# Attention scores in f32r row halves, with three banks of transposed scores and reordered turns

### What does this kernel compute?

```python
xn = _layernorm(x)                                 # x: 4 x 1024 tokens x 256
# attention: 16 heads of 16
q = _rope(split(xn @ Wq + bq)); k = _rope(split(xn @ Wk + bk)); v = split(xn @ Wv + bv)
scores = jnp.einsum('bhnd,bhmd->bhnm', q, k) / jnp.sqrt(jnp.float32(d))
weights = jax.nn.softmax(scores, axis=-1)
inter = jnp.einsum('bhnm,bhmd->bhnd', weights, v)
attn = merge(inter) @ Wo + bo
# experts: 8, each takes its 1024 best tokens
scores = jax.nn.softmax(xt @ Wr, axis=-1)
G, idx = jax.lax.top_k(scores.T, k)
h = gelu(xt[idx] @ W1 + b1); X_e = h @ W2 + b2
ffn = zeros.at[idx].add(G[..., None] * X_e)
return x + attn + ffn
```

### What was edited?

Queries and keys are kept as two f32r parts (high and rest) in place of three bf16 parts, so three products in place of six. A head's stack is 3 x 16 = 48 rows, and 50 with the two rows of maxima in place of three. Heads 0 and 1 of a group lie on partitions 0 to 63, heads 2 and 3 on 64 to 127, and the scores tiles take the heads in the order 2, 0, 3, 1. The transposed scores rotate over three PSUM banks in place of two; the weighted sum has one bank in place of two and is issued behind the unit's third transposed tile. The turned maxima take a place in the rotation of the three banks, the turned outputs a slot of the scores' two. Scores tiles are issued in halves between the transposed ones. The stacks are loaded in four pieces of six DMAs each (queries and keys by halves), at different times of a group, in place of 18 DMAs together. In the norm stage the third part's subtract on VectorE and the second part's cast on ScalarE are gone.

```diff
-TERMS = ((0, 0), (0, 1), (1, 0), (0, 2), (2, 0), (1, 1))
+TERMS = ((0, 0), (0, 1), (1, 0))
 SROWS = DH * len(TERMS)
-MROWS = 3
+MROWS = 2
+HP = 2
+ROWS = P // HP
+HEAD_OF = (2, 0, 3, 1)
...
-        self.qst = sb("qst", [P, 2, 2, HG, HALF], BF16)
-        self.kst = sb("kst", [P, 2, HG, 2, HALF], BF16)
+        self.qst = sb("qst", [P, 2, 2, HG // HP, HALF], F32R)
+        self.kst = sb("kst", [P, 2, HG // HP, 2, HALF], F32R)
...
+    PIECE = HP * len(TERMS)
+    EARLY = 3 * PIECE
+    Q0, K0, K1, Q1 = range(PIECE), range(PIECE, 2 * PIECE), range(2 * PIECE, 3 * PIECE), range(3 * PIECE, 4 * PIECE)
...
             def remainder(t, r, w):
                 dve.wait_ge(s_q1, t * 2 + (w + 1))
-                if not (isinstance(t, int) and t == 0):
-                    dve.wait_ge(s_q3, t * 2 + (w - 1))
-                dve.tensor_tensor(rest[:, w, :], qr[:, r % 2, w, :], parts[:, r % 2, w, 0, :], ALU.subtract).then_inc(s_r1, 1)
-
-            def third(t, r, w):
-                dve.wait_ge(s_q2, t * 2 + (w + 1))
-                dve.tensor_tensor(parts[:, r % 2, w, 2, :], rest[:, w, :], parts[:, r % 2, w, 1, :],
-                                  ALU.subtract).then_inc(s_q3, 1)
+                dve.tensor_tensor(parts[:, r % 2, w, 1, :], qr[:, r % 2, w, :], parts[:, r % 2, w, 0, :].bitcast(F32),
+                                  ALU.subtract).then_inc(s_q2, 1)
...
-    SB, TB, OB = 0, 4, 6
+    SB, TB, OB = 0, 4, 7
...
+    SLOTS = QT * HG + 2
+    M_AFTER = {(TURN_B + 1) * HG + HG - 1: 1, (TURN_A + 1) * HG + HG - 1: 0}
+    ITEMS = [item for n in range(UNITS * HG) for item in ([("max", M_AFTER[n])] if n in M_AFTER else []) + [("tile", n)]]
+    BANK = {item: n % 3 for n, item in enumerate(ITEMS)}
...
             def group(b, r):
                 g, par = b * 4 + r, r % 2
+                nb, nh = b + (r + 2) // 4, (r + 2) % 4
+                put_max(g, par, 1)
+                sp.wait_ge(st_ready, g * (UNITS * HG) + QT * HG)
+                stacks.load(sp, nb, nh, par, stacks.Q0)
+                sp.wait_ge(st_ready, g * (UNITS * HG) + (QT + QT // 2) * HG)
+                stacks.load(sp, nb, nh, par, stacks.K0)
                 put_max(g + 1, 1 - par, 0)
-
                 sp.wait_ge(st_ready, g * (UNITS * HG) + UNITS * HG)
-                stacks.load(sp, b + (r + 2) // 4, (r + 2) % 4, par)
-                put_max(g + 1, 1 - par, 1)
+                stacks.load(sp, nb, nh, par, stacks.K1)
+                stacks.load(sp, nb, nh, par, stacks.Q1)
...
-                    if not (isinstance(g, int) and n < 2):
-                        pe.wait_ge(exp_done, n - 1)
-                    pe.matmul(ps[:, TB + j % 2, :], kst[0:SROWS + MROWS, par, j, kt // 4, kt % 4 * P:(kt % 4 + 1) * P],
-                              qst[0:SROWS + MROWS, par, half, j, :],
+                    bank_free(pe, g, ("tile", u * HG + j), last)
+                    rows = slice(j // HP * ROWS, j // HP * ROWS + SROWS + MROWS)
+                    pe.matmul(ps[:, TB + BANK[("tile", u * HG + j)], :], kst[rows, par, j % HP, kt // 4, kt % 4 * P:(kt % 4 + 1) * P],
+                              qst[rows, par, half, j % HP, :],
                               start=True, stop=True).then_inc(st_ready, 1)
...
                 for half in range(2):
-                    last = pe.matmul(ps[:, SB + 2 * (s % 2) + half, :], qst[0:SROWS, par, qt // 4, j, qt % 4 * P:(qt % 4 + 1) * P],
-                                     kst[0:SROWS, par, j, half, :], start=True, stop=True)
-                last.then_inc(s_ready, 1)
+                    last = pe.matmul(ps[:, SB + 2 * (slot_of(s) % 2) + half, :], qst[rows, par, qt // 4, j % HP, qt % 4 * P:(qt % 4 + 1) * P],
+                                     kst[rows, par, j % HP, half, :], start=True, stop=True)
+                    if half == 1:
+                        last.then_inc(s_ready, 1)
+                    yield
...
                     next(ahead, None)
-                    for tile in tiles:
-                        scores(*tile)
+                    if u == TURN_B and not first:
+                        turn_outputs(g, 1, False)
+                    if u == TURN_A:
+                        turn_outputs(g + 1, 0, last)
+                    step(0)
                     next(ahead, None)
+                    step(1)
                     next(ahead, None)
+                    step(2)
                     outputs(g, par, turns, u)
-                    for _ in ahead:
-                        pass
-                    if u == 2 and not first:
-                        turn_outputs(g - 1, 1)
                     if u == TURN_B:
-                        if not first:
-
-                            pe.wait_ge(o_norm, g * 2)
-                        turn_max(g, 1)
-                    if u == QT + 2:
-                        turn_outputs(g, 0)
+                        bank_free(pe, g, ("max", 1), last)
+                        turn_max(g, 1, TB + BANK[("max", 1)])
                     if u == TURN_A and not last:
-                        pe.wait_ge(o_norm, g * 2 + 1)
-                        turn_max(g + 1, 0)
+                        bank_free(pe, g, ("max", 0), last)
+                        turn_max(g + 1, 0, TB + BANK[("max", 0)])
+                    next(ahead, None)
+                    step(3)
```

More of the change, by code:

```diff
@@ L116, in __init__, with load @@
         self.landed = [ctx.enter_context(nc.semaphore("in_stack0")), ctx.enter_context(nc.semaphore("in_stack1"))]
+        self.landed_late = [ctx.enter_context(nc.semaphore("in_late0")), ctx.enter_context(nc.semaphore("in_late1"))]
         self.qs_dram, self.ks_dram = qs_dram, ks_dram
-    LOADS = 3 * len(TERMS)
-    def load(self, sp, b, hg, par, which=range(LOADS)):
-        heads = slice(hg * HG, (hg + 1) * HG)
+    PIECE = HP * len(TERMS)
+    EARLY = 3 * PIECE
+    Q0, K0, K1, Q1 = range(PIECE), range(PIECE, 2 * PIECE), range(2 * PIECE, 3 * PIECE), range(3 * PIECE, 4 * PIECE)
+    def load(self, sp, b, hg, par, which):
         for n in which:
[L124 to L128, removed]
-            else:
-                sp.dma_start(self.qst[rows, par, piece, :, :],
-                             self.qs_dram[TERMS[r][0], b, piece, heads].rearrange("j r s -> r j s")).then_inc(self.landed[par], 16)
+            piece, r, hp = n // self.PIECE, n % self.PIECE // HP, n % HP
+            rows = slice(hp * ROWS + r * DH, hp * ROWS + (r + 1) * DH)
+            heads = slice(hg * HG + hp * (HG // HP), hg * HG + (hp + 1) * (HG // HP))
+            if piece == 1 or piece == 2:
+                sp.dma_start(self.kst[rows, par, :, piece - 1, :].bitcast(F32),
+                             self.ks_dram[TERMS[r][1], b, heads, :, (piece - 1) * HALF:piece * HALF].rearrange("j r s -> r j s"))\
+                    .then_inc(self.landed[par], 16)
+            elif piece == 0:
+                sp.dma_start(self.qst[rows, par, 0, :, :].bitcast(F32),
+                             self.qs_dram[TERMS[r][0], b, 0, heads].rearrange("j r s -> r j s")).then_inc(self.landed[par], 16)
+            else:
+                sp.dma_start(self.qst[rows, par, 1, :, :].bitcast(F32),
+                             self.qs_dram[TERMS[r][0], b, 1, heads].rearrange("j r s -> r j s")).then_inc(self.landed_late[par], 16)
     def load_values(self, sp, g, par):
@@ L227, in norm_stage @@
     at_least = sb("at_least", [P, CHUNK], BF16)
-    above, equal, run_a, run_e, fits = (work[:, n // 2, n % 2 * CHUNK:(n % 2 + 1) * CHUNK] for n in range(5))
+    above, equal, run_a, run_e, fits, slot_f = (work[:, n // 2, n % 2 * CHUNK:(n % 2 + 1) * CHUNK] for n in range(6))
     none = sb("none", [P, CHUNK])
-    slot_f = sb("slot_f", [P, CHUNK])
     counts = sb("counts", [P, 2], BF16)
@@ L279, in norm_stage @@
     s_q1 = sem("s_q1")
-    s_r1 = sem("s_r1")
     s_q2 = sem("s_q2")
-    s_q3 = sem("s_q3")
+    s_ones = sem("s_ones")
     s_qst = [sem("s_qst0"), sem("s_qst1")]
@@ L352, in store_parts @@
                     for w in range(2):
-                        sp.wait_ge(s_q3, b * 8 + (r * 2 + w + 1))
-                        sp.dma_start(q_blocks[q][b, n, w], parts[:, k, w, :, :]).then_inc(s_qst[k], 16)
+                        sp.wait_ge(s_q2, b * 8 + (r * 2 + w + 1))
+                        sp.dma_start(q_blocks[q][b, n, w], parts[:, k, w, :, :].bitcast(F32)).then_inc(s_qst[k], 16)
                     if last:
-                        stacks.load(sp, 0, 0, 0, range(5 * r, min(5 * r + 5, stacks.LOADS)))
+                        stacks.load(sp, 0, 0, 0, range(r * stacks.PIECE, (r + 1) * stacks.PIECE))
             with sp.Fori(0, B - 1) as b:
@@ L363, in _ @@
                 sp.wait_ge(s_qst[k], 2 * 2 * 16)
+            sp.wait_ge(s_ones, HP)
             store_parts(B - 1, True)
@@ L402, in _ @@
             pool.memset(stacks.values[:, :, :, :, DH], 1.0).then_inc(s_one, 1)
+            pool.wait_ge(s_one, 1)
+            for hp in range(HP):
```

(166 more changed lines are left out.)

61 lines of the change are left out of this document (23 added, 38 removed).

### What did one profiled run look like?

The page is one execution under the profiler, slowest core; times in us unless marked ns, Lnnn a source line. Parts: engine busy times, 40 slices in busy tenths (PEclk is TensorE's granted clock), DMA queues, the critical chain, the costliest instruction groups (busy, mean ns, idle before and its releaser), DMA issues. The chain is left out here.

```text
span 1489.8 us, 24488 instructions
## 1 busy us (share of the span) xinstructions
PE 1324.6 (89%) x7302; PEld 689.2 (46%) x7302; DVE 1102.0 (74%) x1619; ACT 779.5 (52%) x1335; POOL 502.3 (34%) x473
## 2 busy tenths in 40 slices
PE   5765636899999999999999999998789999999997
PEld 4543411222222222223222322222469889998897
DVE  6879996688888888888788888883366765577663
ACT  3613221477777777777777777777342342323320
POOL 2320006757666666600000000000244435444353
PEclk9878655899999999999999999999999999999999
DMA  5322356142454235421333133300562444434522
GB/s 171 113 39 93 106 138 110 33 73 58 68 82 73 63 61 86 73 35 23 50 43 42 16 50 50 42 9 1 165 217 45 104 111 92 88 73 102 114 29 29
DMA packets 109192, 110.69 MB, mean 74 GB/s; under 512 B 24017, under 2 KB 95452, under 8 KB 109152
## 3 DMA queue, kind: packets, MB, share of 16 engines
q1 hardware_dynamic: 86064, 88.53, 27.6%
q0 software_dynamic: 23088, 21.66, 8.9%
HBM read 67.00 MB, written 64.24 MB: 88 GB/s over the span
## 5 line engine op out<-in xcount | busy, mean ns | idle before, releaser
L1069 DVE TENSOR_REDUCE mx<-psum 128x1 f32<-128x1024 f32 x512 | 602.4, 1219 | 128.9 <-PE psum L931 127.6
L1043 ACT ACTIVATE pt<-psum 128x512 f32<-128x512 f32 x1024 | 568.0, 596 | 222.5 <-PE psum L919 217.9
L919 PE MATMUL psum<-qst,kst 99*128 99x512 bf16 x1024 | 338.0, 388 | 32.9 <-ACT pt L1043 20.0
L931 PE MATMUL psum<-kst,qst 96*128 96x512 bf16 x1024 | 277.0, 389 | 10.7 <-DVE mx L1069 6.8
L889 POOL DMA_INDIRECT slot_rows<-stage,where x256 | 250.6, 979 | 101.6 <-issue 68.8
L944 PE MATMUL psum<-pt,vgr 128*17 128x512 f32 x2048 | 272.9, 605 | 0.7 <-ACT pt L1043 0.7
L919 PEld LDWEIGHTS psum<-qst,kst 99*128 99x128 bf16 x1024 | 86.1, 97 | 382.4 <-ACT pt L1043 331.3
L1252 POOL COPY turn<-heads 128x256 f32 (+1 forms) x32 | 17.4, 551 | 444.6 <-PEq L1333 423.6
L931 PEld LDWEIGHTS psum<-kst,qst 96*128 96x128 bf16 x1024 | 97.0, 98 | 140.1 <-DVE mx L1069 35.3
L1376 PE MATMUL psum<-w_high,h_high 128*128 128x256 f32 x512 | 145.0, 283 | 0.0
L1376 PE MATMUL psum<-w_high,h_low 128*128 128x256 f32 x512 | 144.2, 282 | 0.0
(11 more groups left out here) (143 smaller groups left out, 1332.7 us busy)
## 6 DMA issues: line engine op xcount, KB each, us to landing
w<-in_W SPq DMA_DIRECT2D x16, 1024.0 KB, 6.9
qst<-q_parts SPq DMA_DIRECT2D x192, 64.0 KB
kst<-k_parts SPq DMA_DIRECT2D x96, 128.0 KB
rows<-slot_rows SPq DMA_DIRECT2D x8, 1060.0 KB, 5.8
q_parts<-parts SPq DMA_DIRECT2D x16, 384.0 KB, 2.7
k_parts<-parts SPq DMA_DIRECT2D x16, 384.0 KB, 3.4
vgr<-values SPq DMA_DIRECT2D x16, 272.0 KB, 2.4
stage<-xrow POOLq DMA_DIRECT2D x32, 132.5 KB, 2.5
```

The costliest lines, as they stand in the source:

```text
L919: pe.matmul(ps[:, TB + j % 2, :], kst[0:SROWS + MROWS, par, j, kt // 4, kt % 4 * P:(kt % 4 + 1) * P], qst[0:SROWS + MROWS, par, half, j, : ...
L931: last = pe.matmul(ps[:, SB + 2 * (s % 2) + half, :], qst[0:SROWS, par, qt // 4, j, qt % 4 * P:(qt % 4 + 1) * P], kst[0:SROWS, par, j, hal ...
L1043: act.activation(pt[:, u % 2, j, :], ps[:, TB + j % 2, :], ACT.Exp, scale=SCALE).then_inc(exp_done, 1)
L1069: dve.tensor_reduce(mx[:, qt // 4, j, qt % 4:qt % 4 + 1], ps[:, SB + 2 * (s % 2):SB + 2 * (s % 2) + 2, :] .rearrange("p b n -> p (b n)"), ...
```

### What were the times without the change?

| | before |
|---|---|
| time, median of 3 runs | 1486.17 us (1486.1 to 1487.19) |
| the profiled execution: time, span | 1491.41 us, 1489.8 us |
| TensorE busy | 1324.6 us, 89% |
| VectorE busy | 1102.0 us, 74% |
| ScalarE busy | 779.5 us, 52% |
| GpSimd busy | 502.3 us, 34% |
| mean granted TensorE clock | 0.945 |

### What was predicted before the run?

VectorE was taken to bound attention at 39.5 us a group, with 42 us expected. From 1486 us, 90 us came off for attention and 20 us for the norm stage: 1376 us, range 1340 to 1430 us.

### What happened to the run time?

Run time went up by 7.0%.

| | before | after |
|---|---|---|
| time, median | 1486.68 us (1486.1 to 1487.8, 4 runs) | 1590.8 us (1587.58 to 1594.9, 4 runs) |
| ratio | 1 | 1.0701, 95% interval 1.0674 to 1.0728 |
| first scores matmul, start | 227.1 us | 216.2 us |
| last copy of a group's outputs | 1052.8 us | 1152.6 us |
| VectorE's wait for scores, over the kernel | 127.6 us | 265.8 us |

A forecast was written before the change was run, and what follows sets the result against it.

The forecast's parts named there:

- The sum of the attention stage: Attention: 6 us less in each of about 15 steady groups, 90 us in all.
- 42 us a group, 6 us less: Attention: a group (two half groups of finished outputs) goes from 48.1 us to 42 us.
- VectorE is then last: Attention: with paired row halves saving TensorE 18 us a group, VectorE sets the pace with 39.5 us.
- the fixed order: Attention: VectorE's instructions stay in a fixed order, so no perfect VectorE stream; 42 us a group taken, not 39.5.
- Turned outputs in one of the scores tiles' two slots: Attention: turned outputs take one of two score slots, a second reason for 42 us a group, not 39.5.
- The third bank and the weighted sum before the fourth tile shorten the hand-over.: Attention: both changes shorten the hand-over between TensorE and ScalarE; no separate size given.
- Row halves overlap: Attention: scores and transposed matmuls run side by side; perfect pairing removes 18 of TensorE's 36.8 us a group.
- The element type costs nothing: Attention matmuls of 512 columns: f32r takes 390 to 395 ns, bf16 379 to 384 ns.
- Norm stage, 20 us: Ahead of attention: the third-part subtract, 22.0 us in 32 pieces, goes; nearly all on the path, 20 us saved.
- The way to the other side: Rival in attention: low clock and no overlap, about 60 us a group, kernel near 1650 us; slower had chance 0.05.
- 43 us of full-clock work a group: Attention, in the rival: a group's full-clock work without overlap, about 60 us at the low clock.

### Why was the prediction wrong?

- **Main cause of the outcome.** The kernel became slower because of the new issue order. Attention works in units, each with four transposed scores tiles, one weighted sum and two scores tiles, a and b, whose row maxima VectorE takes. The change issues the two halves of b on either side of the weighted sum, in TensorE's fixed queue. The weighted sum then waits for VectorE's maximum of a tile that could only be completed after the previous weighted sum. A unit takes 3.26 us in place of 2.88. With b issued whole behind the weighted sum, and nothing else changed, the kernel took 1418.5 us in place of 1590.8; with only the new issue order put in the kernel before, that one went from 1487.7 to 1539.6 us.
- **The sum of the attention stage.** The step that failed was "42 us a group, 6 us less", together with "VectorE is then last". The bound of 39.5 us of VectorE a group was right as a bound, but bounds by busy time say nothing of a loop through two engines. A group took 55.8 us (two half groups of 27.9) and VectorE was busy for 208 us of 300. The prediction named the fixed order as a worry and priced it at 2.5 us over VectorE's bound, without following one tile through it. Following it needs only durations in the kernel before: weighted sum 1.0 us, a maximum 1.2 us, a matmul's 0.4 us twice, 3.0 us in all and already over 2.88.
- **Turned outputs in one of the scores tiles' two slots.** Named as a worry too, inside the same 2.5 us. The unit that holds them took 4.55 us in place of 3.26, once a half group, so 2.6 us a group. With b whole behind the weighted sum that unit still took 3.95 us in place of 2.61, and a group 44.8 us. So of the 13.8 us a group that the forecast missed, 11.0 went with the issue order and the low clock, and the 2.8 left are about what these units add. No run put the turned outputs elsewhere.
- **"The third bank and the weighted sum before the fourth tile shorten the hand-over."** The second half is wrong in its premise: the kernel before already issued the weighted sum behind the third transposed tile. ScalarE waits for transposed tiles for 87.9 us in 300 where it waited for 75.7, as the loop starves it too; with b whole behind the weighted sum it waits for 56.0. What the third bank is worth by itself no run shows.
- **Row halves overlap.** Right. A transposed tile and a scores half in different row halves start within 0.01 us of each other (538.08 and 538.09 us). The Trainium skill states in "TensorE: Matmul & The Clock Gate", part 3 on packing small matmuls, that small matmuls placed in different tiles of the array run concurrently; the trace agrees. With the heads in an order that puts neighbouring matmuls in the same half, a unit at full clock took 3.47 us in place of 3.26. With all matmuls in place and b kept whole the change does gain: 0.9534 of the time before, 69 us less. No run separates what the overlap gives of that from the third bank and the rest.
- **The element type costs nothing.** Right for the matmul: in f32r one of 512 columns took 0.39 us where it followed another closely, in bf16 0.38 to 0.39 us. What the forecast left out is its weight load, 0.18 to 0.19 us at full clock against 0.10 us: behind a wait it stands open, and the first half of b, held up by the maximum, put 0.43 us between itself and the weighted sum, where bf16 put 0.32.
- **Norm stage, 20 us.** Right in direction, too large: attention began 10.9 us earlier. The third-part subtract (22.0 us) is gone, but the loop's first product began at 93.1 in place of 88.9 us, and VectorE was busy for 94.13 us of 100 in place of 96.99.
- **The way to the other side.** The prediction's rival, a kernel near 1650 us, needed a low clock and halves that do not overlap. It started from 43 us of full-clock work a group, which is worked out from no row (TensorE's busy share gives 46.5 us before the change), and scaled all of it by the clock. The halves overlap, and the low clock came only in part: about 68 us at half clock, in which a unit took 4.70 us, cost some 68 x (1 - 3.26 / 4.70) = 21 us. The loop's 0.38 us in each of 248 units makes 94 us. Together 115 us, against 111 us measured for attention. This sum is rough: it takes the turns and loads to cost as much as before, and the last group's last twelve units, which have no scores tiles, to be like the others.

### What carries over to other kernels?

When work is interleaved more finely in an in-order queue, follow one buffer round its full cycle: who fills it last, who frees it, and what stands in the queue between the fill and the next use. A tile filled in two pieces must not have a long instruction between them, if that instruction stands behind the next first piece as well. A busy-time bound per engine is the best case only; add the longest closed loop through two engines before believing it, and if all engines' busy shares fall at once, look for such a loop. When one loop is broken, the next one sets the pace, and it can run through another engine: with b whole it was the one through ScalarE's exponential.

### What did the runs show of the hardware?

- The granted clock fell to 0.50 in the middle of steady attention in two kernels. In the changed kernel (0.94 over 480 to 780 us, TensorE busy for 266 us of 300) the stretches lasted some 15 us, as from 670 to 685 us. With the heads in the other order (0.83, TensorE busy for 268 us) one lasted from 760 to 880 us. Ahead of the fall at 669 us in the changed kernel, from 650 us on, TensorE's waits were none longer than 0.51 us. With b whole ahead of the weighted sum, with b whole behind it, and with the new issue order in the bf16 kernel (TensorE busy for 279, 293 and 293 us) it stayed at 1.00. What brought the clock down no run isolates. The Trainium skill says in "TensorE: Matmul & The Clock Gate", part 1, that the gate is set by how busy TensorE has been of late, and that its two states are half and full rate. The stretches at 0.50 and 1.00 agree with the second; on the first the runs here show no more than the busy times above.
- A low clock prices a loop at less than double: 4.70 us against 3.26 us. The maximum of 1.2 us and its hand-over took 1.28 us at either level, as they run on VectorE; the weighted sum went from 0.99 to 1.84 us.
- An f32r weight load of 128 columns took 0.18 us with 48 or 50 rows and 0.19 us with 128, in the kernel with b whole behind the weighted sum: filling fewer rows did not shorten it.
